# Statistics of three layer norms taken one layer earlier, and one projection given its own block

### Which function is being tuned?

```python
x = x + attn_a0(layernorm(x), ...)    # layer 1, decayed attention, ends in y @ w_proj
x = x + ffn0(layernorm(x), ...)       # layer 2, 7 routed experts with capacity + 1 shared
x = x + attn_b0(layernorm(x), ...)    # layer 3, recurrent
x = x + ffn0(layernorm(x), ...)       # layer 4
x = x + attn_a1(layernorm(x), ...)    # layer 5, multi-query attention
x = x + ffn1(layernorm(x), ...)       # layer 6, 8 routed experts + 1 shared
x = x + attn_b1(layernorm(x), ...)    # layer 7, retention
x = x + ffn1(layernorm(x), ...)       # layer 8

def _layernorm(x, g, b, eps=1e-05):
    mu = jnp.mean(x, axis=-1, keepdims=True)
    var = jnp.mean((x - mu) ** 2, axis=-1, keepdims=True)
    return (x - mu) * jax.lax.rsqrt(var + eps) * g + b
```

### What does the change do?

Layer 1's projection leaves the norm block of layer 2 and becomes a block of its own, `project_add`, tile by tile (16 steps of one transpose, one copy, one product, one sum), with two buffers on each side. The norm block of layer 2 then is a plain one.

In the norms of layers 4, 7 and 8 the first three batches' statistics (`Ahead.count`, `Ahead.spread`) are taken in the layer in front, on VectorE, after that batch's last sum into `X`: in layer 3 during the last three slots, in layer 6 inside the last chunk of the experts, whose turn is taken out of VectorE's loop, in layer 7 in its heads' slots. For layer 8 the roots, the reciprocals and the normalising of the three batches are done in layer 7 too, the normalising of all four tiles by GpSimd. The norm block then counts batch 3 and finishes what is left. Table loads of ScalarE for the root (and in layer 3 for the logarithm) are placed ahead by hand. In layers 6 and 8 the experts' first products wait for `Wg` and `Wu` alone; `sel` and `Wd` have a semaphore of their own.

```diff
+            def finish(b):
+                dve.wait_ge(std_ready.sem, std_ready.at(b + 1))
+                nc.vector.reciprocal(rs[:, b, :], sd[:, b, :]).then_inc(rs_ready.sem, 1)
+                dve.wait_ge(rs_ready.sem, rs_ready.at(b + 1))
+                normalise(nc.vector, b, range(TPB - POOL_TILES)).then_inc(norm_ready.sem, 1)
+
+            if ahead is not None:
+                ahead.count(own, B - 1)
+                if not NORMALISED:
+                    finish(0)
+                ahead.spread(own, B - 1)
+                for b in range(max(NORMALISED, 1), B):
+                    finish(b)
+                own.close()
+                return
...
+            if ahead is not None:
+                for b in range(NORMALISED, B - 1):
+                    root(b)
+                copy(0)
+                root(B - 1)
+                for b in range(1, B):
+                    copy(b)
+                return
...
-                pe.wait_ge(norm_ready.sem, norm_ready.at(b + 1))
+                if b >= NORMALISED:
+                    pe.wait_ge(norm_ready.sem, norm_ready.at(b - NORMALISED + 1))
...
-class RowProjection:
...
+class Ahead:
...
+    def count(self, own, b):
         for t in range(TPB):
+            ins = self.nc.vector.bn_stats(self.stats[:, b, t, :], self.X[:, b * TPB + t, :])
+        own.link(ins)
+
+    def spread(self, own, b):
         for t in range(TPB):
+            ins = self.nc.vector.bn_aggr(self.mv[:, b, t, :], self.stats[:, b, t, :])
+        own.link(ins)
+        self.nc.vector.tensor_scalar(self.ve[:, b, :], self.mv[:, b, :, 1], self.scale, self.offset, ALU.mult, ALU.add).then_inc(self.var_ready.sem, 1)
...
+def project_add(nc, S, X, Y, W, ident, KT, bias_row=None, ones_row=None):
...
+            def transposes(n):
+                if n >= 2:
+
+                    pe.wait_ge(copied.sem, copied.at(n - 1))
+                for k in range(KT):
+                    ins = nc.tensor.transpose(tp[:, n % 2, k * P:(k + 1) * P], Y[:, n, k * P:(k + 1) * P], ident[:, :])
+                ins.then_inc(turned.sem, 1)
+
+            transposes(0)
+            for n in range(NT):
+                if n + 1 < NT:
+                    transposes(n + 1)
+                pe.wait_ge(copied.sem, copied.at(n + 1))
+                if n >= 2:
+
+                    pe.wait_ge(added.sem, added.at(n - 1))
+                for k in range(KT):
+                    ins = nc.tensor.matmul(op[:, n % 2, 0:P], yT[:, n % 2, k * P:(k + 1) * P], W[:, k, :],
+                                           start=(k == 0), stop=(k == KT - 1 and bias_row is None))
...
+                    ins = nc.scalar.activation(yT[:, n % 2, lo:hi], tp[:, n % 2, lo:hi], ACT.Copy)
+                ins.then_inc(copied.sem, 1)
...
+                dve.wait_ge(ready.sem, ready.at(n + 1))
+                nc.vector.tensor_tensor(X[:, n, :], X[:, n, :], op[:, n % 2, 0:P], ALU.add).then_inc(added.sem, 1)
...
# routed_experts (layers 6 and 8)
+            pe.wait_ge(*rest_here)
             pe.wait_ge(parted.sem, parted.at(1))
...
+            if ahead is not None:
+                nc.scalar.preload_act_table(ACT.Sqrt)
...
+                    if counting and 1 <= f <= 2 * Ahead.BATCHES:
+                        if f == 1:
+                            dve.wait_ge(added.sem, added.at(Ahead.BATCHES))
+                        (ahead.count, ahead.spread)[(f - 1) % 2](own, (f - 1) // 2)
...
# retention_heads (layer 7): ScalarE, GpSimd, VectorE
+                if late(t, 6) is not None:
+                    ahead.root(act, late(t, 6))
...
+                if late(t, 7) is not None:
+                    ahead.normalise(pool, late(t, 7))
...
+                if late(t, 6) is not None:
+                    dve.wait_ge(added.sem, added.at(2 * late(t, 6) + 2))
+                    ahead.count(own, late(t, 6))
+                    ahead.spread(own, late(t, 6))
+                if late(t, 7) is not None:
+                    ahead.invert(dve, late(t, 7))
...
# recurrent (layer 3): ScalarE, VectorE
+                        if done == B - 1:
+                            nc.scalar.preload_act_table(ACT.Ln)
...
+                nc.scalar.preload_act_table(ACT.Sqrt)
...
+                    if s >= SLOTS and q < Ahead.BATCHES:
+                        if q == 0:
+                            dve.wait_ge(added.sem, added.at(Ahead.BATCHES))
+                        ahead.count(own, q)
+                        ahead.spread(own, q)
...
-        return RowProjection(nc, S, X, Y, wo, ident)
+        project_add(nc, S, X, Y, wo, ident, 1)
```

More of the change, by code:

```diff
@@ L101, in stand_alone, with norm_transpose @@
     engine.sem_inc(signal.sem, 1)
-def norm_transpose(nc, S, X, xnT, ident, twice=False, gain=None, shift=None, xn=None, logits=None, Wr=None, load=None, pad=None, came=None, here=None, feed=None):
+def norm_transpose(nc, S, X, xnT, ident, twice=False, gain=None, shift=None, xn=None, logits=None, Wr=None, load=None, pad=None, came=None, here=None, feed=None, ahead=None):
     scale, offset = (1.0 + EPS, EPS * EPS) if twice else (1.0, EPS)
@@ L108, in norm_transpose @@
         room = Room(nc, ctx)
-        if xn is None:
+        if xn is None and not (ahead is not None and ahead.normalised):
             xn = room.sb("xn", [P, NT, P], F32)
-        stats, mv = room.sb("stats", [P, 2, TPB, 6]), room.sb("mv", [P, 2, TPB, 2])
-        ve, sd, rs = room.sb("ve", [P, B, TPB]), room.sb("sd", [P, B, TPB]), room.sb("rs", [P, B, TPB])
+        if ahead is None:
+            SLOTS, NORMALISED = 2, 0
+            stats, mv = room.sb("stats", [P, SLOTS, TPB, 6]), room.sb("mv", [P, SLOTS, TPB, 2])
+            ve, sd, rs = room.sb("ve", [P, B, TPB]), room.sb("sd", [P, B, TPB]), room.sb("rs", [P, B, TPB])
+        else:
+            SLOTS, NORMALISED = B, ahead.normalised
+            stats, mv, ve, sd, rs = ahead.stats, ahead.mv, ahead.ve, ahead.sd, ahead.rs
+            if NORMALISED:
+                xn = ahead.xn
         tp = room.ps("tp", [P, B, T], F32)
@@ L122, in normalise @@
                 ins = engine.tensor_scalar(xn[:, b * TPB + t, :], X[:, b * TPB + t, :],
-                                           mv[:, b % 2, t, 0:1], rs[:, b, t:t + 1], ALU.subtract, ALU.mult)
+                                           mv[:, b % SLOTS, t, 0:1], rs[:, b, t:t + 1], ALU.subtract, ALU.mult)
             return ins
@@ L185, in _ @@
                 pad(pool)
-            for b in range(B):
+            for b in range(NORMALISED, B):
                 pool.wait_ge(rs_ready.sem, rs_ready.at(b + 1))
@@ L205, in copy @@
                     nc.scalar.activation(dst, tp[:, b, :], ACT.Identity, bias=shift, scale=gain).then_inc(entered.sem, 1)
-            if feed is not None:
-                feed.copies(act, 0)
-                feed.copies(act, 1)
+            if ahead is not None:
[6 more added lines that the diff above has]
+                return
             root(0)
             for b in range(1, B):
-                if feed is not None and b + 1 < B:
-                    feed.copies(act, b + 1)
                 root(b)
@@ L242, in _ @@
                 score(B - 1)
-    for s in (var_ready, std_ready, norm_ready, rs_ready, pool_norm):
+    for s in (var_ready, std_ready, rs_ready, pool_norm):
         s.passed(B)
+    norm_ready.passed(B - NORMALISED)
     turned.passed(B)
@@ L263, in products @@
     def products(self, pe, b):
-        pass
-    def copies(self, act, b):
         pass
@@ L310, in close @@
         self.ready.passed(B)
-class RowProjection:
[L315 to L325, removed]
-        for t in range(TPB):
[L327 to L338, removed]
-        for t in range(TPB):
[L340 to L358, removed]
@@ new lines, with __init__, root, invert @@
+class Ahead:
+    BATCHES = B - 1
+    def __init__(self, nc, S, X, buffers, xn, twice, normalised):
+        self.nc, self.X, self.xn = nc, X, xn
+        self.stats, self.mv, self.ve, self.sd, self.rs = buffers
+        self.scale, self.offset = (1.0 + EPS, EPS * EPS) if twice else (1.0, EPS)
+        self.normalised = normalised
+        self.var_ready, self.std_ready, self.rs_ready, self.pool_norm = S["var"], S["std"], S["centred"], S["squared"]
+    def count(self, own, b):
+        for t in range(TPB):
+            ins = self.nc.vector.bn_stats(self.stats[:, b, t, :], self.X[:, b * TPB + t, :])
+        own.link(ins)
+    def spread(self, own, b):
+        for t in range(TPB):
+            ins = self.nc.vector.bn_aggr(self.mv[:, b, t, :], self.stats[:, b, t, :])
+        own.link(ins)
+        self.nc.vector.tensor_scalar(self.ve[:, b, :], self.mv[:, b, :, 1], self.scale, self.offset, ALU.mult, ALU.add).then_inc(self.var_ready.sem, 1)
+    def root(self, act, b):
+        act.wait_ge(self.var_ready.sem, self.var_ready.at(b + 1))
+        self.nc.scalar.activation(self.sd[:, b, :], self.ve[:, b, :], ACT.Sqrt).then_inc(self.std_ready.sem, 1)
+    def invert(self, dve, b):
```

(111 more changed lines are left out.)

### Where does the old version spend its time?

How to read it: one execution, slowest core, us unless ns; L and a number is a source line. 1 busy time by engine, 2 the same in 40 slices (tenths; PEclk the granted TensorE clock), 3 DMA queues, 4 the chain that set the end, 5 groups by cost and what they waited for, 6 DMA issues and landing times. The chain is left out here.

```text
span 1583.5 us, 21598 instructions
## 1 busy us (share of the span) xinstructions
PE 1387.3 (88%) x7738; PEld 781.9 (49%) x7738; DVE 996.3 (63%) x1930; ACT 637.3 (40%) x1354; POOL 407.1 (26%) x424
## 2 busy tenths in 40 slices
PE   4599997989599778976999999999999779878998
PEld 2133334666233356653666666676344346653443
DVE  6588984723678765244889999854444565543444
ACT  4555553422243442221777777643322203224221
POOL 2244442455200024532434433312200001123000
PEclk9599997899799969986999999999999898959999
DMA  4121104211243060130111111120000200020000
GB/s 109 40 75 36 34 11 160 81 28 34 94 120 96 23 240 15 33 129 13 32 31 28 28 28 28 28 78 1 0 1 0 68 9 1 2 70 0 7 7 13
DMA packets 44140, 72.46 MB, mean 46 GB/s; under 512 B 11205, under 2 KB 24102, under 8 KB 43262
## 3 DMA queue, kind: packets, MB, share of 16 engines
q1 hardware_dynamic: 41354, 65.96, 13.7%
q0 software_dynamic: 2688, 5.21, 1.2%
HBM read 48.57 MB, written 14.29 MB: 40 GB/s over the span
## 5 line engine op out<-in xcount | busy, mean ns | idle before, releaser
L1967 ACT ACTIVATE prob<-sc,nmax 128x512 f32<-128x512 f32 (+3 forms) x256 | 131.6, 525 | 13.6 <-DVE nmax L2016 12.9
L2028 DVE TENSOR_SCALAR prob<-prob,inv 128x512 f32<-128x512 f32 (+3 forms) x256 | 125.8, 543 | 3.4
L552 DVE TENSOR_TENSOR su<-sg,pu 128x512 f32<-128x512 f32 x78 | 53.6, 687 | 115.5 <-ACT sg L491 115.5
L2016 DVE TENSOR_REDUCE nmax<-sc 128x2 f32<-128x1024 f32 (+3 forms) x128 | 102.3, 820 | 34.8 <-PE sc L1918 33.5
L2394 ACT ACTIVATE pt<-st 128x512 f32<-128x512 f32 (+1 forms) x192 | 90.2, 522 | 81.1 <-PE st L2305 55.2
L1977 ACT ACTIVATE probT<-tp 128x1024 f32<-128x1024 f32 (+1 forms) x96 | 84.7, 882 | 85.5 <-PE tp L1928 85.5
L427 PE MATMUL po<-hid,Wd 128*128 128x512 f32 x208 | 110.6, 614 | 7.6 <-DVE hid L556 7.6
L416 PE MATMUL pa<-xnT,Wg 128*128 (+1 forms) x208 | 110.3, 612 | 4.8 <-ACT su L479 4.1
L491 ACT ACTIVATE sg<-pa 128x512 f32<-128x512 f32 x78 | 46.6, 597 | 164.2 <-PE pg L420 164.2
L417 PE MATMUL pu<-xnT,Wu 128*128 (+1 forms) x208 | 109.1, 607 | 0.0
L1914 PE MATMUL sc<-kT,qT 64*128 64x128 f32 (+3 forms) x512 | 96.5, 475 | 4.5 <-POOL qT L1997 4.5
(11 more groups left out here) (350 smaller groups left out, 2808.9 us busy)
## 6 DMA issues: line engine op xcount, KB each, us to landing
vb<-v_rows SPq DMA_DIRECT2D x32, 256.0 KB, 5.2
shifted<-plain SPq DMA_DIRECT2D x128, 64.0 KB
outbox<-zeros SPq DMA_DIRECT2D x8, 512.0 KB, 6.0
back<-outbox SPq DMA_DIRECT2D x8, 512.0 KB, 6.5
Wg<-in_ff_wg SPq DMA_DIRECT2D x2, 1792.0 KB
Wu<-in_ff_wu SPq DMA_DIRECT2D x2, 1792.0 KB
Wd<-in_ff_wd SPq DMA_DIRECT2D x2, 1792.0 KB
rows_in<-xn SPq DMA_DIRECT2D x8, 256.0 KB, 4.6
```

Of the source, the lines that this page charges most:

```text
L1967: ins = nc.scalar.activation(prob[:, s % 3, e, at:at + w], sc[:, s % 2, e, at:at + w], ACT.Exp, bias=nmax[:, s % 3, e, i:i + 1], accum_out ...
L2016: ins = nc.vector.tensor_reduce(nmax[:, s % 3, :, i], sc[:, s % 2, :, at:at + w], AX.X, ALU.max, negate=True)
L2028: ins = nc.vector.tensor_scalar(p, p, inv[:, s % 3, e, i:i + 1], None, ALU.mult)
```

### How long did it take before?

| | us |
|---|---|
| time before, median of 3 runs | 1585.14 (1583.21 to 1586.24) |
| the profiled execution: its time, and its span in the trace | 1585.65, 1583.5 |
| TensorE busy in the span | 1387.3 (88%) |
| VectorE busy | 996.3 (63%) |
| ScalarE busy | 637.3 (40%) |
| GpSimd busy | 407.1 (26%) |
| norm block of layer 2, with the projection of layer 1: first instruction to the next block's | 255.85 to 285.36 |
| norm block of layer 4 | 562.40 to 577.53 |
| norm block of layer 7 | 1256.12 to 1267.35 |
| norm block of layer 8 | 1399.53 to 1414.69 |
| granted TensorE clock over 255.8 to 285.4, over 562.4 to 577.5, over 1399.5 to 1414.7 | 0.57, 0.50, 0.50 |
| granted TensorE clock over 1320 to 1364, inside layer 7's retention heads | 0.95 |
| VectorE busy over 1320 to 1364 | 28.17 of 44 |

### What happened to the run time?

Run time went down by 0.78%.

Four executions took 1568.57 to 1574.55 us, with a median of 1572.56; a fifth, of 2274.08 us at a clock of 0.55, was in a slow state and is left out. Against the kernel before the ratio is 0.9922, 95% interval 0.9904 to 0.9940: 0.0078 x 1585.14 = 12.4 us faster, 9.5 to 15.2. The forecast was 8.1 us faster, 1577 us in a range of 1573 to 1581.5.

A forecast was written before the change was run, and what follows sets the result against it. At layer handovers TensorE waits for the first batch's statistics, then runs transposes and logits at the lower clock. Gains of 1.7, 1.4, 0.5, 1.4 and 3.3 us less 0.3 sum to 8.0, so 1577.1 us; range 1573 to 1581.5.

The forecast's parts named there:

- Layer 8: Opening of layer 8's norm: first transposes start without waiting 3.6 us, first copy still awaits router's weights; gain 3.3 us.
- Layer 4: Opening of layer 4's norm: chain shortens from 3.5 to about 2.3 us, TensorE then busy to the end; gain some 1.4 us.
- The end of layer 3: Logarithm's table load, forecast alongside layer 4's gain: a further gain of 0.5 us.
- Layer 7: Layer 7's norm: VectorE's cadence shortens by over 2 us, but SyncE's loads until 1265.5 us limit the gain to 1.4 us.
- The counting in layers 3, 6 and 7: Moved statistics fit into VectorE's idle time in these layers; 0.3 us charged in layer 7's heads.
- the projection's own block: Layer 2: sixteen steps at the lower clock, 11.2 us plus 1.5; with the 15.1 us norm 27.8 against 29.5, gain 1.7.
- The feared side: Projection steps cost 1.25 us each, losing 7 us in layer 2; 3.4 us delays retention heads: 1589 us; slower's chance 0.04.

### Why was the prediction wrong: the direction held, one gain was put at a third of its size?

The kernel was forecast to become 8.1 us faster, 1577 us in a range of 1573 to 1581.5. It became 12.4 us faster, and its median of 1572.56 us lies just below that range.

**The main cause of the gain is the statistics taken ahead.** With them alone, and the projection left in layer 2's norm block, the kernel was 8.1 us faster than the kernel before (5.2 to 10.9), where the whole change beside it gained 12.7 us (10.6 to 14.7). An earlier session gave 16.7 us (9.2 to 24.2) for the statistics alone. The forecast for that part was 8.0 - 1.7 = 6.3 us, which lies in the narrower interval; that its terms add up so well is in part luck, as a miss in layer 7 cancels two in layers 4 and 8. Each term by the traces before and after:

- Layer 8: 3.3 us forecast, 15.16 to 11.23 = 3.9 us measured. The transposes start with the block, and the first copy then waits for the router's weights, as forecast; it starts 1.8 us after the block. TensorE is busy for 10.4 of the 11.23 us.
- Layer 4: 1.4 us forecast, 1.89 measured. The first transposes come 1.3 us sooner. The forecast had TensorE busy from there to the end, but before it waited 0.94 us more for the second batch; that wait is 0.40 us now, and the batches follow closer by 0.6 us in all.
- The end of layer 3, with the logarithm's table loaded early: 0.5 us forecast. From the square's start to the logarithm's it is now 548.68 - 546.86 = 1.82 us against 553.41 - 551.01 = 2.40, so 0.58. Less than the load of 1.28 us is won, because TensorE's product for the variance ends later than ScalarE's copy. The Trainium skill, page "ScalarE: Activation LUTs", section "What ACT_TABLE_LOAD costs", puts a switch of tables at about 1283 ns for the load and about 1380 ns for a drain. The trace agrees on the load (1.28 us) and shows no drain (a load at 549.38 is followed by its function at 550.67).
- Layer 7: 1.4 us forecast, 0.74 measured. SyncE's loads set the end, as forecast: issue ends at 1261.25 and the copies end 1.7 us before that. What was left out is that SyncE then waits 0.8 us for a load to land, so that the next block starts at 1262.45.
- The counting in layers 3, 6 and 7: 0.3 us was charged for the heads of layer 7, 95.32 to 95.39 us measured. It went into VectorE's idle time: VectorE's busy time there rose from 48.9 to 53.1 us.

**The term that failed is the projection's own block.** It was put at 0.68 us of TensorE's work a tile at the lower clock, 0.7 us with waits, and 12.7 us in all, a gain of 1.7. It took 8.87 us at the upper clock, 0.48 us a tile, in every trace of the change, and with the norm block at 15.14 us (forecast 15.1) layer 2 became 29.51 - 24.01 = 5.5 us shorter. Sixteen tiles at 0.48 us in place of 0.70 are 3.5 of the 3.8 us that the block fell short of its 12.7.

The price of a step was right for the level: where the same block had a clock of 0.57 in its first 3.5 us, a tile took 0.67 us there. The level was wrong. It was read from a batch whose eight weight loads took 1.83 us, behind TensorE's first wait for the norm. The trace before also has the other price, ahead of that wait, in TensorE's weight loads:

```profile
259.71 1.05 PEld L340 LDWEIGHTS op<-wo,yT 128*128 128x128 f32 x8
264.29 0.71 PEld L237 LDWEIGHTS tp<-ident,xn 128*128 128x128 f32 x4 [3.52 <-DVE xn L122]
```

The granted clock was 1.00 over the products of the first line (259.90 to 260.96 us) and 0.50 from the second line to the end of the block. With the statistics ahead and the projection in the norm block it was the same: eight products in 1.06 us ahead of a wait of 3.7 us, in 1.91 us behind it. In a block of its own the projection has no such wait, only some of 0.3 to 0.5 us for its own copies. The page "TensorE: Matmul & The Clock Gate" of the Trainium skill, section 'Part 1: The HAM clock gate (the "warmup" mystery)', says that the throttled state is the default and that activity releases it. These rows agree with that. The opening of layer 8 does not fit it as simply: TensorE was busy there for 10.43 of 11.23 us and the clock was 0.50 throughout. No run measured TensorE held idle ahead of the block, so that the wait is what brings the clock down rests on the order of these rows. The small steps are not the reason: with four steps of four tiles the block took 8.36 us.

A part of the 5.5 us is luck. The projection's work began at the lower level before (the first eight products took 2.08 us) and at the upper level after. The change does not fix where it begins: with the block of its own as the only change it began at the lower level too, and took 10.00 us. Like with like, the block of its own saves 29.51 - 25.15 = 4.4 us where both began low and 28.6 - 24.0 = 4.6 us where both began high, against the forecast 1.7.

**What of layer 2's saving reaches the end is not settled.** The trace shows 4.6 us less in layer 2 for the block of its own (28.6 us without it, statistics ahead in both). At the end of the kernel it was 1.4 us (4.3 faster to 1.4 slower) with the block as the only change, and 0.9 and 1.3 us by the medians, 1.0 and 4.6 us by the ratios, when the whole change ran beside the change without it. Nothing after layer 2 was found that takes time back in every execution. In two of the three traces of the change half of it was lost right behind the block: in layer 2's experts, between the same two products of TensorE, 35.5 and 35.3 us passed, against 33.0 to 33.1 in the six other traces. Two of these by windows, the change's first trace and its second:

```profile
293.29:328.79 35.50, 29.63 (x179) 22.39 (x177) 20.40 (x29) 9.41 (x16) 17.59 (x15) 0.97 0.04 12
294.20:327.27 33.07, 30.11 (x178) 23.52 (x177) 18.40 (x26) 9.41 (x16) 19.46 (x14) 0.95 0.04 10
```

Longer stretches with the same instructions vary by 3 us from one execution to the next, and that hides the rest. So of the 4.3 us by which the forecast was short (12.4 - 8.1), the openings of the first trace put 3.8 on layer 2, 0.6 on layer 8, 0.5 on layer 4 and -0.7 on layer 7, while the times alone show only that the whole change gains more than 8.1 us; how the excess divides at the end of the kernel stays open.

**The feared side did not come.** A round trip of 1.25 us a tile and 3.4 us of delay in the heads were the way to a slower kernel; a tile took 0.48 us, and at the same clock of 0.82 the heads of layer 7 took 95.4 us with the moved work and 95.3 without it.

### What carries over to other kernels?

Where all engines enter a layer together, what the first batch waits for stands in the time, and taking it into the layer in front wins until the next wait: list what the opening waits for next (here router weights, load issue and a load's landing), since that bounds the gain. Work that does not depend on such a chain can be better off outside it than interleaved with it: here it ran through, at 1.00 or soon rising to it, where behind the chain's first wait it had 0.50. Price it at the clock it will have after the move, and look for rows of it at both levels. A saving of 0.3% in one stretch can be certain in the trace and still not be provable at the end, so compare stretches as well as times.

### What did the runs show of the hardware that was not expected?

- Stretches with the same instructions come out at different lengths, with the granted clock. The heads of layer 7 took 92.63 us at 0.86, 95.36 at 0.82 and 98.75 at 0.78 (the first in a kernel without the statistics in them, the other two in the same kernel), the experts of layer 6 162.5 to 166.5 us at 0.99 to 0.96 (again the shortest without the statistics). TensorE's first 78 instructions in layer 8's experts took 37.7 and 37.9 us at 0.83 in the two traces without the statistics ahead, 34.6 to 35.0 at 0.90 to 0.91 in five of the six with them, and 38.0 at 0.83 in the sixth. The same block of the projection at the same place took 8.87 us at 1.00 and 10.00 us at 0.83. The Trainium skill, page "TensorE: Matmul & The Clock Gate", section 'Part 1: The HAM clock gate (the "warmup" mystery)', says that the window in which the gate watches TensorE runs freely and is not reset when a kernel starts. The two lengths of that block agree with it.
- The kernel before had a median of 1585.1 us on one chip, 1592.0 and 1583.3 in the two sessions behind it. A difference of 5 us between two of these kernels says little unless both ran in the same session.
